# Patch products of a vision-transformer tower read from a dense step-by-patch buffer that ScalarE fills

**Profile.** The page is one execution under the profiler, slowest core; times in us unless marked ns, Lnnn a source line. Parts: engine busy times, 40 slices in busy tenths (PEclk is TensorE's granted clock), DMA queues, the critical chain, the costliest instruction groups (busy, mean ns, idle before and its releaser), DMA issues.

```text
span 1094.9 us, 20492 instructions
## 1 busy us (share of the span) xinstructions
PE 997.4 (91%) x6474; PEld 749.4 (68%) x6475; DVE 616.1 (56%) x2238; ACT 482.8 (44%) x1011; POOL 391.5 (36%) x495
## 2 busy tenths in 40 slices
PE   2999999999999999999999999999999988659881
PEld 2646666777777776767676767776887767558771
DVE  7134253564757475756565656657555565446662
ACT  1224444545445444454444544453434232138770
POOL 6010011122324233332323242424233244539995
PEclk8888999999999999999999999999758576569996
DMA  7852340421404040404041322000000050024334
GB/s 173 190 115 57 89 94 8 86 66 29 94 1 100 1 99 4 96 5 93 5 93 30 68 53 45 10 0 10 2 10 11 1 184 6 6 54 53 52 49 97
DMA packets 75734, 61.28 MB, mean 56 GB/s; under 512 B 8120, under 2 KB 72348, under 8 KB 75484
## 3 DMA queue, kind: packets, MB, share of 16 engines
q1 hardware_dynamic: 64684, 54.58, 21.1%
q0 software_dynamic: 7808, 4.83, 3.4%
q10 hardware_dynamic: 3184, 1.14, 0.6%
HBM read 51.45 MB, written 11.75 MB: 58 GB/s over the span
## 4 chain that ended last, share of the span: by engine, by line
PE 67%; issue 13%; POOL 11%; DVE 4%; DMA 2%; SPq 1%; ACT 1%; POOLq 0%; DVEq 0%
PE ps_t L896 26%; PE ps_a L940 5%; PE ps_e L927 5%; PE ps_s L907 5%; POOL rs_m L529 3%; PE ps_a L957 3%; PE ps_e L916 2%; PE ps_a L1054 2%; PE ps_a L1036 2%; PE ps_a L1094 2%; PE ps_a L971 2%; PE ps_f L964 2%; POOL rows_by_expert L853 2%; POOL km L806 2%; PE ps_a L1010 1%
## 5 line engine op out<-in xcount | busy, mean ns | idle before, releaser
L896 PE MATMUL ps_t<-arena,w_tok 128*128 128x256 f32 x672 | 347.6, 649 | 6.0 <-ACT arena L1181 6.0
L896 PEld LDWEIGHTS ps_t<-arena,w_tok 128*128 128x128 f32 x672 | 127.7, 205 | 89.1 <-issue 81.8
L1181 ACT ACTIVATE eT<-ps_e 65x260 f32<-65x260 f32 x128 | 49.0, 383 | 270.1 <-PE ps_e L916 269.5
L1519 DVE RECIPROCAL rcx<-ps_e 65x4 f32<-65x4 f32 x128 | 22.5, 176 | 177.1 <-PE ps_e L927 176.4
L806 POOL TENSOR_TENSOR km<-kT,head_mask 128x260 f32<-128x260 f32 x128 | 78.5, 622 | 103.8 <-PE ps_s L907 103.7
L798 POOL TENSOR_TENSOR rs_f<-ve_f,mhalf 65x4 f32<-65x4 f32 x32 | 32.7, 1021 | 205.3 <-DVE ve_f L1383 205.3
L916 PEld LDWEIGHTS ps_e<-ident,e 65*65 65x65 f32 x512 | 57.6, 161 | 70.8 <-issue 70.2
L1181 ACT ACTIVATE arena<-arena 28x1792 f32<-28x1792 f32 x48 | 90.9, 1893 | 30.2 <-DMA arena<-in_x 29.1
L927 PEld LDWEIGHTS ps_e<-va,eT 65*65 65x65 f32 x1024 | 82.5, 156 | 16.9 <-ACT eT L1181 8.0
L927 PE MATMUL ps_e<-va,eT 65*65 65x17 f32 x1024 | 88.8, 221 | 5.2 <-ACT eT L1181 4.9
L907 PE MATMUL ps_s<-km,qT 128*65 128x260 f32 x256 | 92.2, 445 | 0.8 <-POOL km L806 0.6
(11 more groups left out here) (241 smaller groups left out, 1942.3 us busy)
## 6 DMA issues: line engine op xcount, KB each, us to landing
arena<-in_x SPq DMA_DIRECT2D x192, 196.0 KB
osb<-rows_by_expert SPq DMA_DIRECT2D x40, 66.0 KB, 2.0
h_rows<-h SPq DMA_DIRECT2D x16, 130.0 KB
out<-h_rows SPq DMA_DIRECT2D x1, 2080.0 KB, 8.5
arena<-in_L_ffn_W SPq DMA_DIRECT2D x1, 2048.0 KB, 8.8
arena<-in_L_tok_W SPq DMA_DIRECT2D x1, 1176.0 KB, 5.6
h_rows<-hT_all SPq DMA_DIRECT2D x2, 512.0 KB
rows_by_expert<-ts,pos_i POOLq DMA_INDIRECT x64, 2.2
```

The source lines that it names most:

```text
L896: mm = nc.tensor.matmul(ps_t[:, 0:GI * NPP], w_tok[:, s, :], v[:, :, s], start=(s == 0), stop=(s == STEPS - 1))
L1181: nc.scalar.activation(dst, src, ACT.Copy).then_inc(s, 1)
```

**Starting point.**

| what | value |
|---|---|
| median of 3 runs | 1097.05 us |
| span of the profiled execution | 1094.9 us |
| TensorE matmul busy | 997.4 us (91%) |
| VectorE busy | 616.1 us (56%) |
| ScalarE busy | 482.8 us (44%) |
| GpSimd busy | 391.5 us (36%) |
| share of the chain that ended last: TensorE, of it the patch products (L896) | 67%, 26% |
| patch products (L896), matmul records, busy | 672, 347.6 us |

**Reference program.**

```python
# tokens: 8 x 8 patches of 28 x 28 pixels and 3 colours, 2352 -> 128
patches = X.reshape(B, C, 8, 28, 8, 28).transpose(0, 2, 4, 1, 3, 5).reshape(B, 64, 2352)
tokens = einsum('bpi,hi->bph', patches, W) + b
h = concat([cls, tokens], 1) * pos_embed                 # 64 x 65 x 128
# slice attention: 8 heads, 32 slices
xn = layernorm(h)
w = softmax((xn @ Wx.T + bx per head) @ Wslice.T / temperature)
st = einsum('bhnd,bhnm->bhmd', xn @ Wfx.T + bfx, w) / (w.sum(tokens) + 1e-5)
h = h + (attention(st, Wq, Wk, Wv) spread back by w) @ Wout.T + bout
# attention of 8 heads of 16, then experts, with two layer norms
x1 = layernorm(h + attention(h) @ Wo + bo) * g1 + beta1
y  = (gelu(x1 @ W1[e] + b1[e]) @ W2[e] + b2[e])  for e = argmax(x1 @ Wg + bg)
out = h + layernorm(x1 + y) * g2 + beta2
```

**Patch.** ScalarE copies all 21 columns of a group, in eight pieces (two or three steps each), from the pixel buffer into a new dense buffer `xd` [128, 21, 256], and the three tails (the columns 21 to 27) into partitions 96 to 123 of it. The patch products read `xd[0:124, s, :]`, 256 neighbouring values, and 124 instead of 128 rows. There is one `xd`: a piece for group i+1 is copied in pass i, a slot after TensorE has used the same steps of group i; the last piece and the last tail are copied in slot 0 of the pass that uses them. The pixel buffer is released by ScalarE's copies, no longer by TensorE's products. All passes are unrolled on every engine (before, passes 8 to 13 or 8 to 15 were a loop). The normalised rows of the attention (`x_all`, all 64 images) become a ring of four groups, which with two more waits makes room for `xd`.

```diff
+    KP = 96 + PS
+    T_AT = [4, 6]
+    T_DONE = [4, 6, 8]
+    XR = 4
-    LOOP0 = 8
...
-        x_all = sb("x_all", [S, B, D])
+        x_ring = sb("x_ring", [S, XR * GI, D])
+        xd = sb("xd", [T128, STEPS, GI * NPP])
...
-        def bodies(eng, body, end=G, start=0):
-
-            for i in range(start, LOOP0):
-                body(i, i // 2, i % 2)
-            with eng.Fori(LOOP0 // 2, end // 2, 1) as j:
-                for p in range(2):
-                    body(j * 2 + p, j, p)
-            for i in range(end, LAST):
+        def bodies(eng, body, start=0):
+
+            for i in range(start, LAST):
                 body(i, i // 2, i % 2)
...
-            if not isinstance(g, int) or g >= 2:
-                upto(eng, s_tok, 1, g - 2)
+            if g >= 2:
+                upto(eng, s_xm, 8, g - 2)
+                upto(eng, s_xq, C, g - 2)
...
-                v = xbuf[p].rearrange("p (a n) -> p a n", n=PS)
...
-                    if s % TAIL == 0:
-                        upto(pe, s_tail, C, g, s // TAIL + 1)
-                    mm = nc.tensor.matmul(ps_t[:, 0:GI * NPP], w_tok[:, s, :], v[:, :, s],
+                    if s == s0:
+                        upto(pe, s_xm, 8, g, slot + 1)
+                    if s == s0 or s % TAIL == 0:
+                        upto(pe, s_xq, C, g, s // TAIL + 1)
+                    mm = nc.tensor.matmul(ps_t[:, 0:GI * NPP], w_tok[0:KP, s, :], xd[0:KP, s, :],
                                           start=(s == 0), stop=(s == STEPS - 1))
-                if slot == 7 and half == 0:
-                    mm.then_inc(s_tok, 1)
+                    if s == s0 + n_ - 1:
+                        mm.then_inc(s_pt, 1)
...
-            def pixel_tail(n, p, c):
...
-                px = xbuf[p].rearrange("p (a n) -> p a n", n=PS)
-                copy(px[96:96 + PS, :, c * TAIL:(c + 1) * TAIL], px[32 * c:32 * c + PS, :, STEPS:PS], s_tail)
+            def pixel_columns(g, k):
+
+                if k == 0:
+                    act.wait_ge(s_x[g % 2], (g // 2 + 1) * 16 * C * GI)
+                s0, n = sum(T_SLOT[:k]), T_SLOT[k]
+                upto(act, s_pt, 8, g - 1, k + 1)
+                px = xbuf[g % 2].rearrange("p (a n) -> p n a", n=PS)
+                copy(xd[0:96, s0:s0 + n, :], px[0:96, s0:s0 + n, :], s_xm)
+
+            def pixel_tail(g, c):
+
+                upto(act, s_pt, 8, g - 1, T_DONE[c])
+                px = xbuf[g % 2].rearrange("p (a n) -> p n a", n=PS)
+                copy(xd[96:96 + PS, c * TAIL:(c + 1) * TAIL, :], px[32 * c:32 * c + PS, STEPS:PS, :], s_xq)
...
-            pixel_tail(1, 0, 0)
+            act.wait_ge(s_x[0], 16 * C * GI)
+            pixel_tail(0, 0)
+            for k in range(4):
+                pixel_columns(0, k)
+            pixel_tail(0, 1)
+            for k in range(4, 7):
+                pixel_columns(0, k)
...
-                    if slot == 6 and T and (not isinstance(i, int) or i + 1 < G):
-                        pixel_tail((i + 1) // 2 + 1 if isinstance(i, int) else j + p + 1, 1 - p, 0)
...
-                    if slot in (1, 3) and T:
-                        pixel_tail(i // 2 + 1 if isinstance(i, int) else j + 1, p, (slot + 1) // 2)
+                    if slot == 0 and T:
+                        pixel_columns(i, 7)
+                        pixel_tail(i, 2)
+                    if slot > 0 and on(i, -1):
+                        pixel_columns(i + 1, slot - 1)
+                        if slot in T_AT:
+                            pixel_tail(i + 1, T_AT.index(slot))
```

More of the change, by code:

```diff
@@ L199, in vit_tower_kernel @@
         s_gapz = sem("blocks_zeroed")
-        s_tail = sem("pixel_tail_copied")
-        s_tok = sem("patch_products")
+        s_xm = sem("pixel_columns_dense")
+        s_xq = sem("pixel_tail_dense")
+        s_pt = sem("patch_products_by_slot")
         s_hT = sem("tokens_transposed")
@@ L425, in vit_tower_kernel @@
         blank = [hT_cols[:, c0:c0 + E * RW].rearrange("p (e n) -> p e n", e=E) for c0 in (7 * R, 7 * R + E * RW)]
-        wx_nat = x_all[0:DH, 3 * H:4 * H, :]
-        wfx_nat = x_all[0:DH, 0:H, :]
+        wx_nat = h2[0:DH, :, :, :].rearrange("p a b n -> p (a b) n")
+        wfx_nat = oxT[0:DH, :, :].rearrange("p a n -> p (a n)")[:, 0:H * D].rearrange("p (h n) -> p h n", h=H)
         wout_nat = hT_all[:, 0:2, 0:256].rearrange("p a n -> p a n")
-        wq_nat = x_all[0:DH, H, 0:DH]
-        wk_nat = x_all[0:DH, H, DH:2 * DH]
+        wq_nat = x_ring[0:DH, 0, 0:DH]
+        wk_nat = x_ring[0:DH, 0, DH:2 * DH]
         wv2 = kT[:, 0, 0:2 * DH]
         wout_raw = km[:, :, :, :].rearrange("p a h n -> p (a h n)")[:, 0:4 * D]
[L433 to L440, removed]
+        wsl_nat = x_ring[0:M, 1, 0:DH]
+        wslT = x_ring[0:DH, 2, 0:M]
+        idA = x_ring[0:DH, 3, :]
+        pos_nat = x_ring[0:S, 4, :]
+        bsl_row = x_ring[0:1, 5:7, :]
+        e_last = x_ring[0:1, 7, :]
+        bx_nat = x_ring[0:DH, 8, 0:H]
+        bfx_nat = x_ring[0:DH, 8, H:2 * H]
         temp_bc = hT_all[:, 3, 0:H]
@@ L730, in body @@
                     sp.dma_start(dst.rearrange("(b s) d -> s b d", s=S), h2[:, 1 - p, :, :]).then_inc(s_hst[1 - p], 16)
-            bodies(sp, body, G - 2)
-            upto(sp, s_tok, 1, G - 1)
+            bodies(sp, body)
+            upto(sp, s_xm, 8, G - 1)
+            upto(sp, s_xq, C, G - 1)
             sp.dma_start(w1_sb[:, :, 0:HID], w1.rearrange("e c n -> c e n")).then_inc(s_moew, 16)
@@ L824, in body @@
                     upto(pool, s_t, 1, f3 - 1)
-                    nc.gpsimd.tensor_tensor(xr[:, :, :], part(x_all, f3, GI), bo_bc[:, :].unsqueeze(1).broadcast_to([S, GI, D]),
+                    nc.gpsimd.tensor_tensor(xr[:, :, :], part(x_ring, f3 % XR, GI), bo_bc[:, :].unsqueeze(1).broadcast_to([S, GI, D]),
                                             ALU.add).then_inc(s_xr, 1)
@@ L889, in patch_products @@
                     upto(pe, s_hT, 1, g - 1)
-                v = xbuf[p].rearrange("p (a n) -> p a n", n=PS)
                 s0, n_, n0_ = sum(T_SLOT[:slot]), T_SLOT[slot], T_FIRST[slot]
-                mm = None
                 for s in range(s0, s0 + n0_) if half == 0 else range(s0 + n0_, s0 + n_):
-                    if s % TAIL == 0:
-                        upto(pe, s_tail, C, g, s // TAIL + 1)
-                    mm = nc.tensor.matmul(ps_t[:, 0:GI * NPP], w_tok[:, s, :], v[:, :, s],
+                    if s == s0:
[3 more added lines that the diff above has]
+                    mm = nc.tensor.matmul(ps_t[:, 0:GI * NPP], w_tok[0:KP, s, :], xd[0:KP, s, :],
                                           start=(s == 0), stop=(s == STEPS - 1))
-                if slot == 7 and half == 0:
-                    mm.then_inc(s_tok, 1)
+                    if s == s0 + n_ - 1:
+                        mm.then_inc(s_pt, 1)
             def scores(g, u, pq):
@@ L1172, in _ @@
             act.preload_act_table(ACT.Exp)
-            def pixel_tail(n, p, c):
-                if c == 0:
-                    act.wait_ge(s_x[p], n * 16 * C * GI)
-                px = xbuf[p].rearrange("p (a n) -> p a n", n=PS)
-                copy(px[96:96 + PS, :, c * TAIL:(c + 1) * TAIL], px[32 * c:32 * c + PS, :, STEPS:PS], s_tail)
+            def pixel_columns(g, k):
[9 more added lines that the diff above has]
+                copy(xd[96:96 + PS, c * TAIL:(c + 1) * TAIL, :], px[32 * c:32 * c + PS, STEPS:PS, :], s_xq)
             def copy(dst, src, s):
                 nc.scalar.activation(dst, src, ACT.Copy).then_inc(s, 1)
-            pixel_tail(1, 0, 0)
+            act.wait_ge(s_x[0], 16 * C * GI)
[5 more added lines that the diff above has]
+                pixel_columns(0, k)
             def body(i, j, p):
@@ L1216, in body @@
                             upto(act, s_xaTp, 1, f1 - 1)
-                            copy(xa[:, :, 0:D - 1], part(x_all, f1, GI)[:, :, 0:D - 1], s_xa)
+                            copy(xa[:, :, 0:D - 1], part(x_ring, f1 % XR, GI)[:, :, 0:D - 1], s_xa)
                     if slot == 1 and F1:
@@ L1303, in body @@
                         copy(oxT[:, slot, :], ps_a3[:, 0:R], s_ox)
-                    if slot in (1, 3) and T:
-                        pixel_tail(i // 2 + 1 if isinstance(i, int) else j + 1, p, (slot + 1) // 2)
+                    if slot == 0 and T:
[5 more added lines that the diff above has]
+                            pixel_tail(i + 1, T_AT.index(slot))
             act.wait_ge(s_gapz, 2)
-            bodies(act, body, G - 2)
+            bodies(act, body)
             act_tail(act)
@@ L1418, in body @@
                         if T:
-                            upto(dve, s_tok, 1, i)
+                            upto(dve, s_pt, 8, i)
                             upto(dve, s_hps, 1, g1)
@@ L1429, in body @@
                         if F1:
-                            norm_apply("f1", lambda b: part(x_all, f1 * GI + b, 1).rearrange("p o n -> p (o n)"),
+                            upto(dve, s_xr, 1, f1 - XR)
```

(2 more changed lines are left out.)

**Estimate beforehand.** TensorE was taken to bound the passes with patch products; savings of 3 x 5 + 13 x 8.3 = 123 us gave 974 us, 8 times in 10 between 930 and 1030 us.

**After the run.** Change in run time: +3.6%.

The changed kernel takes 1135.54 us (median of 4 runs) beside 1096.37 us for the kernel before: 1.036 times as long, 95% interval 1.034 to 1.039. It was forecast to gain 123 us and lost 39.

The account below looks back on a forecast made before the run.

Parts of the forecast that it names:

- TensorE bounds the passes, and dense products save 10.3 us of each, 8.3 after losses: Patch products: 21 dense reads save 0.49 us each, 10.3 us a pass; 8.3 us counted for each of 13 passes.
- The copies add about 7 us of ScalarE to a pass: ScalarE, column copies: 5376 more elements at the old tail rate plus eight instruction starts, from 24 to about 31 us.
- The copies' own waits do not show, and 2 us of a pass cover the waits for other engines: Passes: copies run almost a pass ahead; less slack in the engines' order loses 2 us to ScalarE and VectorE waits.
- TensorE's clock falls if it idles, the strongest way to the slower side (1115 us): Most passes at half the clock: 41 us become over 52, ending near 1115 us; slower by over 0.2% got 0.08.
- The first three passes gain 5 us each: First three passes, short of other work and held by the pixel copies: about 5 us saved in each.
- Unrolling and the ring cost nothing: Unrolled passes and the ring of attention rows: no cost that can be seen.

Follow-up runs that it names:

- strided products with all copies: The changed kernel with all its copies, but its patch products again read one fp32 of every 28 from the pixel buffer: 1189.87 us, 1.085 of before.

**Why the prediction was wrong.**

**Main cause.** ScalarE's new copies read one fp32 of every 28, and at that stride they take twice as long; in ScalarE's fixed order they hold up a small copy (`eT`, the transposed attention weights, 0.38 us) for which TensorE waits. With the same copies reading neighbouring values, and nothing else changed, the kernel took 1027.76 us instead of 1135.54; with the copies cut to four values a partition it took 991.92.

**TensorE bounds the passes, and dense products save 10.3 us of each, 8.3 after losses: right only where the copies cost next to nothing.** A pass is one call of `body`; passes 7 to 15 stand here for the eight passes from slot 3 of the one to slot 3 of the other. Before, TensorE was busy all 414.1 us of them. With the copies cut to four values they took 347.5 us, 8.3 us less for each pass. That this is the forecast's 8.3 to the digit is luck: TensorE's own work fell by 9.6 us a pass ((414.1 - 337.6) / 8) instead of 10.3, and its idle time was 1.2 us instead of 2. With the real copies each pass became 2.9 us longer (437.1 instead of 414.1 us for the eight).

**The copies add about 7 us of ScalarE to a pass: the step that failed first, a term sized wrongly.** They added 14.9 us ((318.75 - 199.69) / 8, by ScalarE's busy time in these passes). The rate was taken from the old tail copies, 1792 values in 1893 ns, and those read runs of seven neighbours. At one of every 28 the tail takes 3475 ns and a piece of 768 takes 1622, so (3475 - 1622) / 1024 = 1.81 ns a value; reading neighbours they take 1694 and 842 ns, 0.83 ns a value. The forecast itself laid TensorE's 0.93 us against 0.44 us to the same stride in the same buffer, and did not ask whether ScalarE would pay it too. Here TensorE's dense patch product at full clock takes 0.43 us, so both engines pay 2.2 times (0.93 / 0.43 and 1.81 / 0.83).

The size of the copies is not all that was missing. Reading neighbours, they added 4.6 us of ScalarE to a pass ((236.38 - 199.69) / 8), less than the 7 of the forecast, and the kernel still took 1027.76 us, 54 more than the 974 forecast. In its eight passes TensorE idled 2.4 us each, near the 2 allowed for, but the clock was 0.94, and TensorE's own work took 358.4 us instead of the 337.6 with four-value copies: 2.6 us of each pass, for which the forecast's sum had no term, since it kept the clock for its slower case. Up to slot 3 of pass 7 that kernel gained 26 us (288.0 instead of 313.7), not the 48 of the sum.

The Trainium skill, "ScalarE: Activation LUTs", section "Step-by-step: what each stage is for", gives 0.833 ns an element for every function; the copies of neighbours agree with 0.83, the strided ones, at 1.81, do not, and there the measurement decides. The Trainium skill, "SBUF — State Buffer", in a note of the section "Door 1: The DMA port swizzle", says that each access that crosses to a new line of 16 bytes pays a penalty, and gives no size for it. A step of 28 fp32 is 112 bytes, and the traces agree in direction on both engines, with 2.2 times.

**The copies' own waits do not show, and 2 us of a pass cover the waits for other engines: half right.** The patch products hardly waited for the dense buffer once the pipeline ran (14.9 us in all, all of it in the first group, before 50 us). The cost came through work that has nothing to do with pixels. In the slots that hold a piece and a tail, 5.1 us of copies stand ahead of `eT`, and TensorE stood up to 4.3 us for it. Over passes 7 to 15 TensorE idled 65.1 us, 8.1 of a pass, against 9.9 us in all with four-value copies. That the place counts, and not the sum alone, is shown by the kernel with the tails cut up over all slots: ScalarE was busy 331.0 us instead of 318.8 in these passes, which took 396.2 us instead of 437.1, and the kernel 1100.38 us.

**TensorE's clock falls if it idles, the strongest way to the slower side (1115 us): it happened, but as a consequence.** The clock of passes 7 to 15 was 0.90 instead of 1.00, and TensorE's own work took 372.0 us instead of the 337.6 that it took at full clock with four-value copies, so 34.4 us went to the clock. But there the same short products ran at a clock of 1.00, so it is the waits that bring it down, not the shorter work. The forecast gave a slower kernel 0.08, with the copies sized at half of what they add.

**The first three passes gain 5 us each: wrong in sign.** The patch products of the fourth group began at 121.9 us instead of 112.7, so 9 us were lost by then, not 15 gained. Up to 110 us TensorE waited 25.2 us for results of ScalarE (14.9 for the dense buffer, 5.5 and 4.8 for two copies of the slice attention), before 6.7; ScalarE was busy 33.78 of the 40 us from 70 to 110, before 15.24. By slot 3 of pass 7 another 17 us were lost: it was reached at 340.0 us instead of 313.7. With neighbours read the fourth group began at 108.2 us and with four-value copies (after a full first group) at 107.2, so even then about 5 us were gained of the 15. With four-value copies slot 3 of pass 7 came at 280.6, 33 us earlier, where the forecast's own sums give 3 x 5 + 4 x 8.3 = 48.

**Unrolling and the ring cost nothing: right.** Alone they took 1095.72 us, 1.001 of before.

Together, in the profiled executions (1094.9 and 1133.4 us): 26.3 us lost up to slot 3 of pass 7, 23.0 in passes 7 to 15, and 10.8 gained back from there to the end, where no copies are left: 38.5 us lost in all. More than half of the loss thus came before the eight passes. It has the same two parts there: up to slot 3 of pass 7 TensorE's own work took 265.6 us, at a clock of 0.83, and its idle time 74.3; with four-value copies they were 231.4, at 0.91, and 49.2.

**What to carry to other kernels.**

Here the engine that took over another's strided read took over its price as well: look for a row of that engine with the same stride, and where there is none, let the slowdown that the first engine shows be one of the cases that you work out. When work is put on an engine that is half idle, don't compare its sum with the pass, but look at what stands behind each new instruction in that engine's order and who waits for it. A TensorE that has no idle time has a clock to lose as well: here 55 us more of waiting in eight passes came with another 34 of slower products, so give the clock a term in the sum.

**What the runs showed of the hardware.**

- Reading one fp32 of every 28 cost both engines 2.2 times: ScalarE 1.81 instead of 0.83 ns a value, TensorE 0.93 instead of 0.43 us for 256 columns. Runs of seven neighbours cost ScalarE little: 1893 ns for 1792 values, against 1694 with all of them neighbours and 3475 with none.
- After a wait of 4.26 us TensorE's next products ran at a granted clock of 0.50 until about 440 us, for 5.5 us (the score product took 0.87 instead of 0.44 us). Over the eight passes the granted clock averaged 0.90 with 65 us of idle time, and 1.00 with 10 us. It is not in proportion: 0.94 with 19 us (copies of neighbours) and 0.94 with 36 us (strided products with all copies).
